# Two attention stages read their block numbers from a table of aligned rows of 16 entries

**Profiler page.** The page is one execution under the profiler, slowest core; times in us unless marked ns, Lnnn a source line. Parts: engine busy times, 40 slices in busy tenths (PEclk is TensorE's granted clock), DMA queues, the critical chain, the costliest instruction groups (busy, mean ns, idle before and its releaser), DMA issues. The chain is left out here.

```text
span 8859.7 us, 153164 instructions
## 1 busy us (share of the span) xinstructions
PE 5932.5 (67%) x33056; PEld 4768.7 (54%) x33057; DVE 5321.9 (60%) x15225; ACT 3001.1 (34%) x7461; POOL 5298.3 (60%) x5307
## 2 busy tenths in 40 slices
PE   0004445535539918887887888788488878887886
PEld 0003445523338816775775776677366656665664
DVE  8002346654442246666666666666588868886887
ACT  0001100000012214443443443444366646654664
POOL 1777777757721126665665666666277747765774
PEclk9997657767769959998998999899799989998998
DMA  2401123333409913344335335334333443343334
GB/s 80 145 2 41 52 69 102 102 77 103 98 30 345 371 50 103 98 92 90 97 96 86 98 97 85 99 97 94 54 96 93 91 73 93 93 82 81 93 93 69
DMA packets 597318, 865.53 MB, mean 98 GB/s; under 512 B 273715, under 2 KB 411445, under 8 KB 595806
## 3 DMA queue, kind: packets, MB, share of 16 engines
q0 software_dynamic: 233280, 595.84, 28.6%
q1 hardware_dynamic: 363934, 268.70, 10.1%
HBM read 740.80 MB, written 125.29 MB: 98 GB/s over the span
## 5 line engine op out<-in xcount | busy, mean ns | idle before, releaser
L1713 POOL DMA_INDIRECT hs<-tab_agnn,rec x1952 | 1891.4, 969 | 945.4 <-issue 533.9
L2156 POOL DMA_INDIRECT hs<-tab_gat,rec x1464 | 1588.3, 1085 | 661.4 <-issue 421.4
L1779 DVE CUSTOM_DVE_ANT_0 prod<-psG,hs 128x256 f32<-128x256 f32 x1952 | 834.2, 480 | 561.8 <-DMA hs<-tab_agnn,rec 392.7
L1842 PE MATMUL psG<-HN,ohT 128*128 x3904 | 1000.2, 399 | 42.7 <-DVE lg L1779 37.2
L1859 PE MATMUL psV<-hs,pr 128*128 128x258 f32 x3904 | 1010.3, 406 | 0.0
L2188 DVE TENSOR_REDUCE mt<-psL 128x2 f32<-128x1024 f32 x732 | 861.6, 1216 | 200.3 <-PE psL L2309 116.3
L1796 ACT ACTIVATE prT<-cand,mn 128x512 f32<-128x512 f32 x488 | 352.4, 722 | 1466.0 <-DVE mn L1739 1447.3
L1859 PEld LDWEIGHTS psV<-hs,pr 128*128 128x128 f32 x3904 | 756.9, 204 | 99.9
L1842 PEld LDWEIGHTS psG<-HN,ohT 128*128 128x128 f32 x3904 | 723.0, 196 | 152.3 <-DVE lg L1779 51.1
L2325 PE MATMUL psV<-msg,oh 128*128 128x260 f32 x2928 | 748.8, 401 | 1.6 <-DVE msg L2233 1.4
L752 PE MATMUL psT<-ident,oh 128*128 128x128 f32 x416 | 103.3, 396 | 906.7 <-DVE oh L717 906.7
(11 more groups left out here) (341 smaller groups left out, 12291.7 us busy)
## 6 DMA issues: line engine op xcount, KB each, us to landing
w<-in_L_gnn_w SPq DMA_DIRECT2D x224, 512.0 KB, 6.1
hs<-tab_agnn,rec POOLq DMA_INDIRECT x1952
fwd_d<-acc SPq DMA_DIRECT2D x10, 2730.0 KB
fw<-fwd_d SPq DMA_DIRECT2D x104, 260.0 KB, 2.8
hs<-tab_gat,rec POOLq DMA_INDIRECT x1464
rec<-rec_d SPq DMA_DIRECT2D x1166, 10.0 KB, 1.9
b<-in_L_gnn_b SPq DMA_DIRECT2D x113, 128.0 KB, 6.4
x<-xbuf SPq DMA_DIRECT2D x112, 128.0 KB, 6.0
```

What stands on the lines that cost most here:

```text
L1713: nc.gpsimd.indirect_dma_start(out=hs[:, j, g, :], out_offset=None, in_=k.tab_agnn, in_offset=bass.IndirectOffsetOnAxis(ap=rec[:, j, g, 0: ...
L1779: ins = V.tensor_tensor_reduce(prod[:, h2, g, :], psG[:, bank(j2, half), m, :], hs[:, j2, g, 0:D], hs[:, j2, g, D:D + 1], 0.0, ALU.mult, A ...
L1842: mm = nc.tensor.matmul(psG[:, bank(j1, half), m, :], ohT[:, j1 % 2, 2 * half + m, :], pick(HN, b, slice(None)).rearrange("p a c -> p (a c ...
L2156: nc.gpsimd.indirect_dma_start(out=hs[:, j, g, :], out_offset=None, in_=k.tab_gat, in_offset=bass.IndirectOffsetOnAxis(ap=rec[:, j, g, 0:1 ...
```

**Timings so far.**

| | us |
|---|---|
| median of the timed executions | 8841.71 |
| span of the profiled execution (153164 instructions) | 8859.7 |
| busy: PE / PEld | 5932.5 / 4768.7 |
| busy: DVE / ACT / POOL | 5321.9 / 3001.1 / 5298.3 |
| angle attention, POOL idle before a gather (L1713), released by PE psV L1859 | 259.1 in 139 waits |
| graph attention, POOL idle before a gather (L2156), released by DVE msg L2233 | 101.7 in 39 waits |
| angle attention, DVE L1779 idle, released by the gather's DMA | 365.8 in 249 waits |

**Reference program.**

```python
def _agnn_layer(h, src, dst, beta, num_nodes):          # 4 layers, one after the other
    h_norm = h * jax.lax.rsqrt(jnp.sum(h * h, axis=-1, keepdims=True) + EPS)
    cos = jnp.sum(h_norm[src] * h_norm[dst], axis=-1)
    logits = beta * cos
    m = jax.ops.segment_max(logits, dst, num_segments=num_nodes)
    ex = jnp.exp(logits - m[dst])
    denom = jax.ops.segment_sum(ex, dst, num_segments=num_nodes)
    alpha = ex / (denom[dst] + EPS)
    msg = alpha[:, None] * h[src]
    return jax.ops.segment_sum(msg, dst, num_segments=num_nodes)
...
def _gat_layer(x, src, dst, W, a_s, a_d, b):             # 3 layers, 4 heads of 64
    ...
    e = jax.nn.leaky_relu(s_src[src] + s_dst[dst], NEG_SLOPE)
    m = jax.ops.segment_max(e, dst, num_segments=n)
    ex = jnp.exp(e - m[dst])
    denom = jax.ops.segment_sum(ex, dst, num_segments=n)
    alpha = ex / denom[dst]
    msg = h[src] * alpha[:, :, None]
    out = jax.ops.segment_sum(msg, dst, num_segments=n)
    return out.reshape(n, HEADS * C) + b
```

**Modification.** The numbers are copied once, at the time of the sort, into a second table `gbr` with one row of 16 entries for each turn, so that every turn's row begins at a multiple of 64 bytes in it. Entry 8 of a row is the turn's first group; the entries before it are the groups of the turns before. The engines' loads start at the multiple of four entries at or below `8 - lag`, so they read 14 numbers on VectorE (13 and 12 before), 10 on TensorE (7 and 9 before) and on ScalarE (9 before), and 6 on SyncE (as before). Sixteen small copies on GpSimd fill the table.

```diff
+ROW = 16
+ROW_AT = 8
+TURNS = -(-(NG + 8) // U)
...
-def group_numbers(k, n, lag):
-    return k.gb[:, n, 2 * U - lag:]
+class RowNumbers(Numbers):
+    def __init__(self, nc, eng, table, name, top=NB - 1, lag=0):
+        super().__init__(nc, eng, table, name, top, ROW_AT + U, 0)
+        self.first = (ROW_AT - lag) // 4 * 4
+        for r in self.regs[:self.first]:
+            eng.free_register(r)
+        self.regs = self.regs[self.first:]
+
+    def load(self, i):
+        for lo in range(0, len(self.regs), self.AT_ONCE):
+            part = self.regs[lo:lo + self.AT_ONCE]
+            self.eng.load(part, self.table[:, ds(i * ROW + self.first + lo, len(part))])
+
+    def at(self, j, lag):
+        return self.eng.snap(self.regs[ROW_AT - self.first + j - lag], min_val=0, max_val=self.top)
+
+def turn_rows(k, n):
+    return k.gbr[:, n, :]
...
+                pool.wait_ge(s_gbd, 112)
+                rowv = k.gbr[:, :, :].rearrange("o n (i c) -> o n i c", c=ROW)
+                for c in range(ROW):
+                    lo = 2 * U - ROW_AT + c
+                    nc.gpsimd.tensor_copy(rowv[:, :, :, c], k.gb[:, :, lo:lo + TURNS * U].rearrange(
+                        "o n (i s) -> o n i s", s=U)[:, :, :, 0])
...
-                    starts = Numbers(nc, sp, group_numbers(k, 1, 0), "start", T, U, 0)
+                    starts = RowNumbers(nc, sp, turn_rows(k, 1), "start", T)
...
-                    blocks = Numbers(nc, dve, group_numbers(k, 0, 7), "block", lag=7)
+                    blocks = RowNumbers(nc, dve, turn_rows(k, 0), "block", lag=7)
...
-                    blocks = Numbers(nc, pe, group_numbers(k, 0, 1), "block")
+                    blocks = RowNumbers(nc, pe, turn_rows(k, 0), "block", lag=1)
...
-                        blocks = Numbers(nc, dve, group_numbers(k, 0, 6), "block", lag=6)
+                        blocks = RowNumbers(nc, dve, turn_rows(k, 0), "block", lag=6)
...
-                        blocks = Numbers(nc, act, group_numbers(k, 0, 3), "block", lag=3)
+                        blocks = RowNumbers(nc, act, turn_rows(k, 0), "block", lag=3)
...
-                        blocks = Numbers(nc, pe, group_numbers(k, 0, 3), "block", lag=3)
+                        blocks = RowNumbers(nc, pe, turn_rows(k, 0), "block", lag=3)
...
-        k.gb = sb("gb", [1, 2, P + 3 * U], I32)
+        k.gb = sb("gb", [1, 2, P + 5 * U], I32)
+        k.gbr = sb("gbr", [1, 2, TURNS * ROW], I32)
```

**After the run.** The edit saved 2.6% of the run time.

After the change the kernel takes 8614.03 us (median of four executions, 8609.25 to 8617.81); before it, over the four executions beside which it was timed, 8846.4 us. The ratio is 0.9739 with a 95% interval of 0.9727 to 0.9751: 232 us less.

The account below looks back on a forecast made before the run. VectorE's register-load stall at turn heads was taken to be on the path; savings of 168 us (angle attention) and 44 us (graph attention) gave 8841.7 - 212 = 8630 us, with 8580 to 8725 us in 8 of 10 cases.

Parts of the forecast that it names:

- VectorE's part: Shorter VectorE stalls at turn heads: 168 us saved in the angle attention, 44 us in the graph attention, 212 us together.
- Aligned reads are thus the quick ones, and the change makes all of them aligned: VectorE's turn heads: starts on a multiple of 16 bytes load quickly; graph attention 0.59 against 2.48 us.
- The prediction's way to a slower kernel: New rows get no quick read, so VectorE's stalls lengthen in both attentions: 8915 us; slower at all had chance 0.02.
- VectorE's stall is on the path: Graph attention: VectorE nearly without gaps; angle attention: GpSimd waits for TensorE, which waits for the stalled VectorE.
- some 3 us are free there before the gathers bind: Angle attention: GpSimd issues 24 gathers in 29.8 us of a 33.2 us turn, leaving some 3 us.
- With 14 numbers a stall of 0.8 us a head is left in the angle attention and of 0.7 us in the graph attention: VectorE's remaining head stalls: 228.5 - 75 x 0.8 = 168 us saved in angle, 83.5 - 57 x 0.7 = 44 us in graph attention.
- the six numbers of a row's second load: VectorE's row load: less gain comes if six numbers are not as quick as eight and four; no separate size given.
- TensorE's and ScalarE's quicker loads give little more: Loads of the two other engines: their speedup adds little beyond VectorE's; no figure given.
- Copying the table: The table's sixteen copies run beside VectorE's long sort loop and cost nothing.

**Why the prediction was right in its total, and where its sum was wrong.**

The prediction gave 8630 us, 8580 to 8725; measured were 8614 us. The total holds, but not by its own sum: VectorE's part came out 48 us smaller than forecast, and TensorE's, which was put at next to nothing, brought some 60 us. That the two nearly cancel is luck. The main cause of the 232 us is that the registers' numbers are now read from addresses on a multiple of 16 bytes: with the same table moved by 4 bytes the kernel takes 8953 us, more than the 8846 us before the change.

- *"Aligned reads are thus the quick ones, and the change makes all of them aligned": right.* With the same table moved by 4 bytes the kernel took 8953 us instead of 8614, VectorE's stall at a head rose from 1.38 to 3.2 us in the angle attention and from 1.04 to 2.9 us in the graph attention. The prediction's way to a slower kernel, rows without a quick read, was priced at 8915 us; the run that made it took 38 us more.
- *VectorE's stall is on the path, and some 3 us are free there before the gathers bind: right for the first, the second not tested.* With VectorE's load of the angle attention alone changed, that stage became 145 us shorter for 139 us less stall. The whole change made the turn 2.3 us shorter, from 33.28 to 30.99 us, and GpSimd's issue is near: in the changed kernel 24 gathers take (1910.2 + 542.7) / 1952 = 1.26 us each, 30.2 us. A further pause at VectorE's head, which delayed its work there by 0.4 us, added only 0.1 us to a turn (8625 us against 8614). That it is the gathers which hide the rest was not tested.
- *With 14 numbers a stall of 0.8 us a head is left in the angle attention and of 0.7 us in the graph attention: the step that was mis-sized.* Left are 1.38 and 1.04 us. The prediction took the six numbers of a row's second load to be as quick as whole fours, and named this as a risk. From the graph attention's heads: 12 aligned numbers leave 0.59 us, 14 leave 1.04, and 16, with the rows read to their end, leave 0.81; off the 16 bytes, 12 leave 2.47 and 14 leave 2.88. So a single number costs about 0.2 us and four aligned ones cost about 0.2 us together; the two left over cost 0.45 us. In the angle attention the same loads leave some 0.34 us more (1.15 us against 0.81 with 16 numbers, 1.38 against 1.04 with 14, 3.22 against 2.88 with 14 off the 16 bytes), which the estimate did not contain. The stalls of VectorE therefore shrank by 243.1 - 104.3 = 139 and 83.5 - 58.8 = 25 us, together 164 us and not 212.
- *"TensorE's and ScalarE's quicker loads give little more": the step that failed.* With TensorE's load of the angle attention alone put back on the old list `gb` the kernel took 8679 us, 65 us more than with the whole change; the stage is 64 us longer. Its stall is 0.40 us longer per head (1.74 instead of 1.34), 29.6 us in all, and the time rose by twice that. The granted clock goes with it: at the longer stall it falls behind the head in 26 of 72 turns (0.79 over 8 us, against 1.00), and such a turn takes 33.2 us instead of 31.05; after the whole change it falls there in none. In all, 31 of 72 turns are over 32.5 us with TensorE's load put back, 4 of 72 after the whole change; the 27 turns at 2.1 us make 57 of the 64 us. The prediction priced VectorE's stall only, and gave no reason for leaving TensorE's out.

So, by the stages of the profiled executions, which lie 245 us apart where the medians lie 232 us apart: 145 us come from VectorE's load in the angle attention, 59 us from TensorE's there (64 us when it alone is put back) and 34 us from the graph attention, where VectorE's stalls shrank by 25 us and the quicker loads of TensorE and ScalarE were not separated; the few left are not assigned. Copying the table cost nothing that shows: the first gather of the angle attention starts 5 us earlier than before.

The clock fell in the turns before the change, too. At one head of the kernel before, TensorE first stands still for VectorE (timeline), and then works at a granted clock of 0.50, the lower of its two levels (1.2 GHz), for some microseconds (the same kernel by stretch; the columns are the length, the busy time of PE, PEld, DVE, ACT and POOL, then the granted clock, the DMA share and GB/s). The last line is a whole turn of that kernel at full clock.

```profile
4922.95 1.08 PE L1851 MATMUL psL<-ident,lg 128*128 128x128 f32 x4 [3.19 <-DVE mn L1739]
```

```profile
4922.05:4926.30 4.25, 3.35 (x10) 2.91 (x11) 3.41 (x14) 2.50 (x5) 2.23 (x3) 0.50 0.44 113
4926.30:4930.55 4.25, 4.25 (x21) 3.53 (x21) 3.10 (x12) 2.44 (x5) 1.83 (x2) 0.72 0.15 33
4888.49:4921.80 33.31, 28.29 (x168) 24.40 (x168) 22.85 (x91) 14.69 (x30) 23.56 (x25) 1.00 0.39 98
```

Of 488 groups of eight matmuls into `psV`, 56 took over 2.5 us instead of 1.91 before the change, 6 after it; the granted clock over the whole angle attention rose from 0.92 to 0.97. The Trainium skill, page "TensorE: Matmul & The Clock Gate", Part 1, has two states of the clock gate, 1.2 and 2.4 GHz, chosen by how busy TensorE was. The trace agrees on the levels, with 0.50 and 1.00 in short stretches and values between only where a stretch holds both. But before the change the lower clock does not show in the length of a turn: seven of its 72 turns ran at 1.00 throughout and lasted 33.2 to 33.3 us, and the median of the other 65 is 33.4 us. With VectorE's load of the angle attention alone changed, the turns at full clock take 31.1 us (median of 48). So VectorE's part is there without any change of clock; how the 145 us divide was not separated by a run.

**What to carry to other kernels.**

Numbers that a loop's head loads from SBUF into registers should begin on a multiple of 16 bytes and come in whole fours, padded if need be: here 16 numbers stall the engine for less than 14, and 14 aligned ones for less than half as long as 14 that begin 4 bytes off. A stall that goes by turns long and short at equal work points to the address, and the loop's stride in bytes tells which turns. Price such a stall on every engine that stands in the chain, TensorE first: what it loses standing still it may lose again at the lower clock behind it, as 29.6 us of stall did here in a loss of 64 us.

**What the runs showed of the hardware.**

- Register loads from SBUF: about 0.2 us for each number off a 16-byte start, about 0.2 us for four numbers on it, with the remainder again at 0.2 us each (the five stalls of the graph attention's VectorE: 0.59, 1.04, 0.81, 2.47 and 2.88 us). In the angle attention 13 and 14 numbers off it left 3.12 and 3.22 us, so that the last one cost only 0.1 us there. The Trainium skill, page "Runtime: NRT & Kernel Launch", section "Instruction fetch mechanics", gives about 200 ns per register for TENSOR_LOAD even in bulk, for loads from HBM. The loads from SBUF here come to the same for numbers read one by one (0.41 us for two more), and for aligned fours to a quarter of that per number.
- A start on a multiple of 8 bytes does not help: that is where the graph attention's slow heads stood before (2.47 us), while those on a multiple of 16 took 0.59 us.
- Some 0.4 us more stall of TensorE once in a turn of 31 us made 31 of 72 turns long ones instead of 4, each some 2.1 us longer. In 26 of the 31 the granted clock fell in the 8 us stretch behind the head (0.79 in the one shown); in the short ones it was 1.00.
